# Values' matmuls for two key tiles at a time, and a new order of the tiles around them

### What is the reference?

```python
att = jnp.einsum('bhqd,bhkd->bhqk', q, k) * scale
att = jnp.where(causal[None, None], att, -jnp.inf)
y = jnp.einsum('bhqk,bhkd->bhqd', jax.nn.softmax(att, axis=-1), v)
attc = jnp.einsum('bhqd,bhkd->bhqk', qc, kc) * scale
y = y + jnp.einsum('bhqk,bhkd->bhqd', jax.nn.softmax(attc, axis=-1), vc)
...
x = x + jnp.tanh(g_xattn[0]) * (y @ Wp + bp)
x = x + jnp.tanh(g_ffn[0]) * moe_top2_of_8(layernorm(x))
```

### What was edited?

The values' matmuls of units u-2 and u-1 are issued together in every even unit u. In each unit the ring tiles that use the whole array are gathered behind the values' place, with at most two narrow tiles ahead of them. The tiles for the maxima come in a mixed order, so `negbelow` gets two copies and is merged at the last cross tile; some linking tiles move to a later unit.

```diff
-            return [("below31", j, 0, g) for j in range(4)] + [("below2", h, 0, g) for h in range(2)] + \
-                   [("diagonal", h, q, g) for q in (0, 2) for h in range(2)] + \
-                   [("cross", j, q, g) for q in range(TT) for j in range(4)]
+            cross = [("cross", j, q, g) for q in range(TT) for j in range(4)]
+            below = [("below31", j, 0, g) for j in range(4)] + [("below2", h, 0, g) for h in range(2)]
+            diagonal = [("diagonal", h, q, g) for q in (0, 2) for h in range(2)]
+            return below[:2] + diagonal[:1] + below[2:4] + cross[:1] + diagonal[1:2] + below[4:] + cross[1:2] + \
+                diagonal[2:3] + cross[2:5] + diagonal[3:] + cross[5:]
...
+        def whole_array(tile):
+            return tile[0] not in ("cross", "below31", "below2")
...
-            turn_unit = ([6, 5, 3, 3] if first else [1, 3, 3, 3])[g]
+            turn_unit = ([6, 6, 4, 4] if first else [2, 4, 4, 4])[g]
...
-                    tiles[2:2] = {3: [("turn_y", 0, None), ("turn_y", 1, None)], 4: [("project", 0, None)]}.get(u, [])
-                    if u == 5:
-                        tiles.insert(1, ("project", 1, None))
+                    tiles += {4: [("turn_y", 0, None), ("turn_y", 1, None)],
+                              6: [("project", 0, None), ("project", 1, None)]}.get(u, [])
...
-                units.append(tiles)
+                narrow = [tile for tile in tiles if not whole_array(tile)]
+                units.append(narrow[:2] + [tile for tile in tiles if whole_array(tile)] + narrow[2:])
...
-            negbelow = sb("negbelow", [P, 3, 2, 2], F32)
+            negbelow = sb("negbelow", [P, 2, 3, 2, 2], F32)
...
-                        if a == 0 and q == 0:
+                        if a == 3 and q == 3:
...
-                            dve.tensor_tensor(on, on, negbelow[:], ALU.min)
+                            dve.tensor_tensor(on, on, negbelow[:, par], ALU.min)
...
-                            if g == 0 and u == 6 and not first:
+                            if g == 0 and u == 7 and not first:
                                 normalise(b)
...
-                            count = len(units[u])
-                            cuts = [0, 0, 1, count] if count < 3 else [0, 1, 2, count] if count == 3 else [0, 1, 3, count] if count == 4 else [0, 2, 3, count]
+                            narrow = [whole_array(tile) for tile in units[u]].index(True) \
+                                if any(whole_array(tile) for tile in units[u]) else min(len(units[u]), 3)
+                            cuts = [0, (narrow + 1) // 2 if narrow < 3 else 1, narrow, len(units[u])]
...
-                                elif u > 0 or not (first and g == 0):
-                                    values(b, g - 1 if u == 0 else g, (u - 1) % 8)
+                                elif u % 2 == 0 and (u > 0 or not (first and g == 0)):
+
+                                    for k in (u - 2, u - 1):
+                                        values(b, g if k >= 0 else g - 1, k % 8)
...
+                values(B - 1, G - 1, 6)
                 values(B - 1, G - 1, 7)
```

More of the change, by code:

```diff
@@ L726, in consume @@
                     elif kind == "below31":
-                        below = negbelow[:, :, a % 2, a // 2:a // 2 + 1]
+                        below = negbelow[:, par, :, a % 2, a // 2:a // 2 + 1]
                         dve.tensor_reduce(below[:, 2], bk_[:, 0:3 * P], X, ALU.max, negate=True)
@@ L730, in consume @@
                     elif kind == "below2":
-                        ins = dve.tensor_reduce(negbelow[:, 1, a, :], bk_.rearrange("p (j n) -> p j n", j=2), X,
+                        ins = dve.tensor_reduce(negbelow[:, par, 1, a, :], bk_.rearrange("p (j n) -> p j n", j=2), X,
                                                 ALU.max, negate=True)
```

### What does the profiler show before the change?

The page is one execution under the profiler, slowest core; times in us unless marked ns, Lnnn a source line. Parts: engine busy times, 40 slices in busy tenths (PEclk is TensorE's granted clock), DMA queues, the critical chain, the costliest instruction groups (busy, mean ns, idle before and its releaser), DMA issues. The chain is left out here.

```text
span 694.3 us, 13605 instructions
## 1 busy us (share of the span) xinstructions
PE 573.8 (83%) x5257; PEld 298.6 (43%) x5257; DVE 505.4 (73%) x1032; ACT 369.4 (53%) x535; POOL 236.9 (34%) x282
## 2 busy tenths in 40 slices
PE   3999889998998999999999989986312899999750
PEld 2555423333334333343334333322212888888740
DVE  4666687898998999889889989602687555665527
ACT  4555206566564766556565657584240555666530
POOL 4100001314221312121232123431475568888730
PEclk9999857999999999999999999998555899999985
DMA  6899600201210320113112102010430122222239
GB/s 144 277 306 363 221 0 1 92 32 65 89 61 32 122 63 8 55 61 123 32 61 92 62 31 93 31 30 1 154 119 24 54 77 83 81 78 76 80 106 298
DMA packets 50594, 65.59 MB, mean 94 GB/s; under 512 B 7600, under 2 KB 41520, under 8 KB 50544
## 3 DMA queue, kind: packets, MB, share of 16 engines
q1 hardware_dynamic: 46800, 54.68, 23.8%
q0 software_dynamic: 3744, 10.23, 4.8%
HBM read 41.43 MB, written 21.89 MB: 91 GB/s over the span
## 5 line engine op out<-in xcount | busy, mean ns | idle before, releaser
L608 ACT ACTIVATE arena<-bank 128x1024 f32<-128x1024 f32 (+3 forms) x256 | 211.8, 864 | 161.7 <-PE bank L1044 160.6
L725 DVE TENSOR_REDUCE negmax<-bank 128x1 f32<-128x512 f32 x256 | 159.8, 682 | 7.1 <-PE bank L920 6.6
L1041 PE MATMUL bank<-q_st,k_st 64*128 64x512 f16 (+3 forms) x512 | 117.1, 345 | 2.3 <-ACT arena L608 1.7
L998 PE MATMUL bank<-arena,v_all 128*32 128x512 f32 (+3 forms) x1024 | 116.8, 528 | 1.3 <-POOL arena L517 0.8
L1044 PE MATMUL bank<-maxrow,pick 64*128 64x512 f16 (+3 forms) x512 | 115.3, 340 | 0.0
L920 PE MATMUL bank<-k_st,q_st 64*128 64x512 f16 x256 | 92.2, 398 | 9.1 <-DVE negmax L725 6.3
L516 POOL TENSOR_TENSOR pool_tick<-half_neg 128x1 f32<-128x1 f32 x64 | 12.4, 193 | 232.2 <-ACT arena L608 231.6
L915 PE MATMUL bank<-k_st,q_st 64*128 64x128 f16 (+2 forms) x448 | 59.2, 252 | 3.3 <-DVE wr_lo L710 1.3
L1466 DVE TENSOR_TENSOR h_lo<-h,h_hi 128x512 f16<-128x512 f32 x39 | 27.1, 694 | 47.8 <-ACT h_hi L1289 47.8
L1570 PE MATMUL bank<-xt,w_slot 128*128 128x128 f16 x936 | 61.3, 224 | 0.0
L920 PEld LDWEIGHTS bank<-k_st,q_st 64*128 64x128 f16 x256 | 23.1, 94 | 87.2 <-DVE negmax L725 59.6
(11 more groups left out here) (209 smaller groups left out, 911.7 us busy)
## 6 DMA issues: line engine op xcount, KB each, us to landing
k_dram<-arena SPq DMA_DIRECT2D x32, 256.0 KB, 3.4
q_st<-q_dram SPq DMA_DIRECT2D x16, 512.0 KB, 4.1
k_st<-k_dram SPq DMA_DIRECT2D x16, 512.0 KB, 4.9
q_dram<-arena SPq DMA_DIRECT2D x16, 256.0 KB, 3.3
w_early<-in_L_ffn_w_dram SPq DMA_DIRECT2D x8, 512.0 KB, 3.6
w_in<-in_L_ffn_w_dram SPq DMA_DIRECT2D x8, 512.0 KB, 4.7
arena<-ys_dram SPq DMA_DIRECT2D x8, 512.0 KB, 7.5
arena<-in_x_dram SPq DMA_DIRECT2D x4, 512.0 KB, 4.7
```

What stands on the lines that cost most here:

```text
L608: act.activation(probs[:, u % 4, 2 * pair:2 * pair + 2, 0:n], bank[:, 2 * pair:2 * pair + 2, 0:n], ACT.Exp).then_inc(s_exp, 1)
L725: ins = dve.tensor_reduce(negmax[:, par, q, c:c + 1], bk_, X, ALU.max, negate=True)
L998: last = pe.matmul(bank[32 * j:32 * j + 32, SUM_BANK, q0:T], v_all[:, b if g >= 0 else b - 1, half, kt, h:h + 32], probs[:, kt, j, 0:T - q ...
L1041: pe.matmul(bank[:, j, 0:T - q0], k_st[rows_of(j), g, half, piece, kt * P:(kt + 1) * P], q_st[rows_of(j), g, half, piece, q0:T], start=Tru ...
```

### How fast was the old version?

| | |
|---|---|
| median of three runs | 697.72 us |
| the profiled execution | 696.0 us, its span 694.3 us |
| TensorE matmuls busy | 573.8 us, 83% |
| VectorE busy | 505.4 us, 73% |
| ScalarE busy | 369.4 us, 53% |
| GpSimd busy | 236.9 us, 34% |

### What did the forecast say?

TensorE was taken as the attention's tightest engine, VectorE leaving room for some 8% at most. Half of 14 us saved came off, about 2 us was added: 9 us net, 697.7 - 9 = 689 us, range 679 to 701.

### What happened to the run time?

New time over old: 1.0237, so slower.

| | before | after |
|---|---|---|
| median of four runs | 697.56 us | 713.71 us (712.39 to 714.74) |
| ratio, 95% interval | | 1.0237 [1.0214, 1.026] |
| the profiled execution, its span | 696.0, 694.3 us | 713.5, 711.8 us |
| last transpose of attention results begins | 478.8 us | 491.1 us |

The kernel is 16 us slower, and the forecast of 689 us was on the wrong side. Of the 17.5 us between the profiled spans, 12.3 lie ahead of the last transpose of the attention. The other 5.2 lie behind it, in the last projection and the experts' stage, whose code the change leaves as it was. The experts' gathers on GpSimd took 57.0 us after and 51.5 before. Why is not known; in the profiles of all eight kernels here the part behind that transpose takes between 215.0 and 220.7 us, so it differs by as much among kernels whose code there is the same.

What follows compares the result with a forecast made beforehand.

Steps and rivals of the forecast that it cites:

- 14 us saved on TensorE: Attention stage: joining 128 values' blocks in pairs removes 64 costs of about 0.22 us each, 14 us of TensorE time.
- better mixture: Attention's ring tiles: spreading diagonal tiles among cross tiles turns about 2 of VectorE's 12.0 us idle time into work.
- the bursts: Joined values' blocks hold TensorE for 1.9 us, then it meets full banks; half of the 14 us is taken off.
- saving per joined pair: Around the values' matmuls: 0.14 us independent of columns plus 0.08 us ahead of a block, about 0.22 us.
- 2.06 us: Ring to VectorE: three full banks feed it this long at 0.688 us a tile, nearly matched by a 1.9 us block.
- full banks in the odd units: Units between joined blocks: TensorE meets full banks there, part of the reason for taking off half of the 14 us.
- strongest way to the other side: Attention's even units: ring not full, VectorE starves about 0.2 us in each of 64 (13 us); TensorE's saving lost; 708 us.

### Why was the prediction wrong?

The prediction was 689 us, from 14 us saved on TensorE and 2 us by a better mixture of tiles, less 7 us for the bursts. The kernel took 713.7 us, against 697.6 before. The main cause is the joined block: with the new order kept and only the values' matmuls put back to one unit at a time, the kernel took 689.6 us, so joining them costs 24.1 us.

- The saving per joined pair, forecast as 0.22 us, was right. Sixteen records take 1.86 us where two separate blocks take 1.00 us each and hold the matmul before the second for 0.08 us more. "TensorEngine Tiling (Array Packing)" of the Trainium skill, under "Key Properties", says that a change of tiling mode drains TensorE; the trace agrees, with 0.14 us beyond the columns and 0.08 us ahead of a block.
- The step that failed is the 7 us taken off for the bursts, half of the saving. Joining was to leave a gain of 7 us and cost 24.1 instead, so the runs put 38 us (14 + 24) where 7 were taken off. The 7 us came from holding a block of 1.9 us against 2.06 us, the time for which three full banks were to feed VectorE at 0.688 us a tile, and from counting full banks in the odd units as a small loss.
- The 2.06 us was too long. VectorE's reductions last 0.69 us but start 0.60 us apart, so a run of three of them took 1.88 us. When a block begins VectorE is already part of the way through the first bank: in the step read here the stock lasted 1.43, 1.61, 0.94 and 1.43 us. It must also last until the first tile behind the block is finished, and that came 2.28, 2.33, 1.48 and 2.56 us after the block's start. So VectorE stood idle for 0.86, 0.72, 0.54 and 1.13 us, 3.25 us in the step; with separate blocks the idle time in the same step was 1.67 us. From 130 us to the last transpose of the attention the stretch is 19.5 us longer than with separate blocks, and VectorE idles for 81.9 us in it against 60.5.
- Three banks cannot repay this, since in the stretch between two blocks TensorE meets full banks and waits: two cross tiles (scores of a head against the context, for the row maxima) then took 0.98 us where one that finds a bank free takes 0.24.
- That the exchange with VectorE turns the saving into a loss is shown for 12 to 17 of these 38 us. With VectorE's cross reductions cut to a quarter of their columns, joined blocks cost 6.7 us instead of 24.1 (7.6 instead of 19.5 us by the end of the attention). The rest, these 7 us and the 14 us saved that do not show even there, stays open. VectorE's holes behind two of the four blocks of a step were still 0.72 and 0.57 us in that kernel. A rival that no run tests is ScalarE by way of the scores: in joined kernels TensorE's score matmuls waited 5.9 us for a bank that ScalarE had to empty, with short reductions 6.4, and in kernels with separate blocks 0.5 us.
- The strongest way to the other side was put at 708 us with a chance of 0.19: the ring is not full when a block begins, and VectorE starves for about 0.2 us in each of 64 units. That VectorE starves and TensorE then meets full banks is what happened. Its condition is not: in 43 of 60 blocks all three banks were in use, and VectorE starved all the same, for 0.54 to 1.13 us in the step read here and not 0.2.
- The profile before had a warning: from 250 to 300 us VectorE was busy 46.15 of 50 us where TensorE was busy 49.57, so it could give away 3.85 us in 50 before it set the pace.
- The better mixture, forecast as 2 us, was mis-sized, and its mechanism was wrong: the new order with separate blocks was 8 us faster than before (689.6 us, ratio 0.9883 [0.9851, 0.9915]), but VectorE's idle time ahead of the diagonal tiles, which the spreading was to turn into work, was 12.0 us before and 12.8 with the new order. With the short reductions the order gained nothing (677.2 against 676.2 us), so the gain hangs on VectorE's load; which waits it removed stays open.
- The end result is thus +24 us from joining and -8 us from the order, 16 us together. On the old order joining cost 29.7 us (727.6 us).
- Another rival was ScalarE's copy of the values' bank, which waited 17.9 us for ends of joined blocks. With that copy one unit later its wait fell to 1.2 us, ScalarE's wait for scores grew by 20.1 us, and the kernel took 712.2 us: the copy is not the cause.
- Not explained: 5.2 of the 17.5 us between the two profiled spans lie behind the attention's last transpose, in the last projection and the experts' stage, which the change leaves alone.

### What carries over to other kernels?

Where two engines exchange work over a few banks and both are nearly always busy (here 0.99 and 0.92 of the time from 250 to 300 us), a long stretch without a tile for the other can cost more than the changes of form it saves. Compare the consumer's stock at the stretch's start, not the ring's capacity, with the time to the first finished tile behind it; take the consumer's pace from the distance between its starts; and price a change of order and a change of grouping each by itself: here one gave 8 us and the other took 24.

### What was not expected of the hardware and the kernel?

A ring with all its banks in use fed VectorE for 1.43 us and not for three times 0.69. Cutting VectorE's work in the kernel before from 505 to 417 us busy gave some 21 us, though TensorE was busy 0.99 of the time between 250 and 300 us: that share did not mean that its stream alone set the pace. And 0.22 us of TensorE's time less in each of 64 places came with a longer time in all three pairs of kernels that differ in the joining alone.
